# Attention steps and expert logits in a new order: a macaron block (experts, memory attention, experts) on one core

## The diff under test

In each attention step: TensorE's order is new (first half of the key and value projection ahead of the residual; rates straight behind the projection they need; second hidden layer before the new state; the four gate products spread singly; logit products of the chunk before between keys and queries). VectorE, ScalarE and GpSimd follow that order: the x statistics are taken ahead of the gradients, the convolutions of queries come first, the gates are read one by one, the AB scan stands ahead of the last two gate reads, the softplus addition is a function of its own. ScalarE loads one table set for Exp and Ln at a named point, and the set for Silu and Tanh at another. The second half of the next x waits for the squared keys and no more for their sum. The last step is written out as a function of its own. In the experts the logits of four tiles are computed with the gate weights as the stationary operand in column tiles of 32, the fifth tile as before; the result is copied and turned, later in the pair.

```diff
...
             def shifted_logits(g):
-                dve.wait_ge(logits_done, g + 1)
-                v.tensor_copy(lg[:], ps[:, 5, 0:PT * E].rearrange("p (i e) -> p i e", e=E)).then_inc(lg_copied, 1)
+                dve.wait_ge(lg_turned, g + 1)
+                v.tensor_copy(lg[:, 0:PT - 1, :],
+                              ps[:, 5, P:2 * P].rearrange("p (i w) -> p i w", w=GATE_COLS)[:, :, 0:E])
+                v.tensor_copy(lg[:, PT - 1, :], ps[:, 5, 2 * P:2 * P + E]).then_inc(lg_copied, 1)
                 dve.wait_ge(lg_copied, g + 1)
...
-                if i == 1 and not last:
-                    low_piece(g + 1, UP[0], f)
+                if i == 1 and f and not last:
+                    low_piece(g + 1, UP[0], f - 1)
...
+            def logits_along(g):
+                act.wait_ge(logits_done, g + 1)
+                s.copy(along[:], ps[:, 5, 0:P]).then_inc(lg_along, 1)
...
                     pe.wait_ge(lg_copied, g)
-                for j in range(PT):
-                    for k in range(KH):
-                        last = mm(ps[:, 5, j * E:(j + 1) * E], normedT[:, k, j * P:(j + 1) * P], t["gate_w"][:, k, :],
-                                  start=(k == 0), stop=(k == KH - 1))
+
+                for k in range(KH):
+                    for j in range(PT - 1):
+                        mm(ps[j * GATE_COLS:(j + 1) * GATE_COLS, 5, 0:P], t["gate_c"][:, k, :],
+                           normedT[:, k, j * P:(j + 1) * P], start=(k == 0), stop=(k == KH - 1))
+                for k in range(KH):
+                    last = mm(ps[:, 5, 2 * P:2 * P + E], normedT[:, k, (PT - 1) * P:PT * P], t["gate_c"][:, k, 0:E],
+                              start=(k == 0), stop=(k == KH - 1))
                 last.then_inc(logits_done, 1)
+
+            def turn_logits(g):
+                pe.wait_ge(lg_along, g + 1)
+                nc.tensor.transpose(ps[:, 5, P:2 * P], along[:], t["ident"][:]).then_inc(lg_turned, 1)
...
+                        if i == 1 and f == 2 and k == 0:
+                            turn_logits(g)
...
-            def prep(c, very_first):
+            def query_decay(c, very_first):
                 pool.wait_ge(ab_ready, c + 1)
                 pool.wait_ge(q_conv, TAPS * c + TAPS)
                 if not very_first:
                     pool.wait_ge(pre2_made, c)
                 g.tensor_tensor(QAB[:], Q[:], AB[:], ALU.mult).then_inc(qab_ready, 1)
+
+            def mix(c, very_first):
+                pool.wait_ge(ab_ready, c + 1)
+                if not very_first:
+                    pool.wait_ge(state_made, c)
...
-                    prep(c + 1, False)
-                if not last:
+                    query_decay(c + 1, False)
+                    mix(c + 1, False)
                     residual(c, par, 0)
                 output_power(c, 1)
                 if last:
                     return
+                residual(c, par, 1)
                 if norm_too:
                     hidden(c + 1, 1 - par, False)
-                residual(c, par, 1)
...
+            def convolve_first(c, par):
+                for lane in (Q, raw_q, conv_q, q_conv), (KV[par], raw_kv, conv_kv, kv_conv):
+                    for n in range(1, TAPS - 1):
+                        tap(c, lane, n)
+
             def convolve(c, par):
-                lanes = [(KV[par], raw_kv, conv_kv, kv_conv), (Q, raw_q, conv_q, q_conv)]
-                for n in range(1, TAPS - 1):
-                    for lane in lanes:
-                        tap(c, lane, n)
-                tap(c, lanes[0], TAPS - 1)
-
+                tap(c, (KV[par], raw_kv, conv_kv, kv_conv), TAPS - 1)
...
-            def decay_scans(c):
+            def decay_scans(c, first):
                 dve.wait_ge(carry_ready, c + 1)
+                if not first:
+                    dve.wait_ge(qab_ready, c)
...
+            def step(c, par, first, norm_too=True):
+                split_turned(c + 1)
                 if first:
-                    decay_scans(c)
+                    decay_scans(c, True)
                 else:
                     slope_of(c)
                     output_mean(c - 1, 1)
                     residual(c)
+                    softplus(c, par)
                     gated_output(c - 1, 1 - par, 1)
                 gradient_norms(c, par)
+                if norm_too:
+                    stats_of(c + 2)
+                if first:
+                    softplus(c, par)
                 thetas(c, par)
                 gradients(c, par)
-                if norm_too:
-                    stats_of(c + 2)
-                if not last:
-                    convolve(c + 1, 1 - par)
-                if not last:
-                    convolve_rest(c + 1)
+                convolve_first(c + 1, 1 - par)
                 decayed_hidden(c)
-                if not last:
-                    momentum_scans(c + 1)
+                convolve(c + 1, 1 - par)
+                convolve_rest(c + 1)
+                gates(c + 1, 1 - par, (0,), first)
+                momentum_scans(c + 1)
                 second_scores(c, par)
-                if not first:
-                    logits(c - 1)
-                if not last:
-                    carry_scans(c + 1, False)
-                    gates(c + 1, 1 - par, (0, 1), first)
-                    memory_scans(c + 1, False)
-                    gates(c + 1, 1 - par, (2, 3), first)
-                    ends(c + 1, 1 - par, first)
-                    decay_scans(c + 1)
-                if last:
-                    earlier_marks(c)
-                output_mean(c, 0)
+                carry_scans(c + 1, False)
+                gates(c + 1, 1 - par, (1,), first)
+                memory_scans(c + 1, False)
+                decay_scans(c + 1, False)
+                gates(c + 1, 1 - par, (2, 3), first)
+                ends(c + 1, 1 - par, first)
                 if norm_too:
                     keys(c + 1, 1 - par, False)
-                if not last:
-                    scores(c + 1)
-                    key_norms(c + 1, 1 - par)
+                output_mean(c, 0)
+                scores(c + 1)
+                if not first:
+                    logits(c - 1)
+                key_norms(c + 1, 1 - par)
                 gated_output(c, par, 0)
...
-            def thetas(c, par, first):
+            def magnitudes(c, par, first):
                 act.wait_ge(gate_read, 4 * c + 4)
                 if not first:
                     act.wait_ge(t_sum, c)
                 s.activation(theta_log[:], GATES[par][:, :, H:], ACT.Abs).then_inc(t_abs, 1)
+
+            def exponentials(c):
                 act.wait_ge(t_abs, c + 1)
                 s.activation(theta_log[:], theta_log[:], ACT.Exp, scale=-1.0).then_inc(t_exp, 1)
+
+            def logarithms(c):
                 act.wait_ge(t_exp, c + 1)
                 s.activation(theta_log[:], theta_log[:], ACT.Ln, bias=1.0).then_inc(t_ln, 1)
+
+            def softplus_table():
+                s.preload_act_table_set("natural_log_exp_and_others")
+
+            def silu_table():
+                s.preload_act_table_set("silu_and_others")
...
+            def step(c, par, first, load=True, final=False):
+                turned(c + 1, False, load)
                 if not first:
                     hidden_turned(c, par, first)
                 gradients(c)
                 if first:
-                    thetas(c, par, True)
-                if not last:
-                    kv_projection(c + 1)
+                    softplus_table()
+                    magnitudes(c, par, True)
+                    exponentials(c)
+                    logarithms(c)
+                    silu_table()
+                kv_projection(c + 1)
+                q_projection(c + 1, False)
                 if not first:
                     result_turned(c - 1, 0)
-                if not last:
-                    last_tap(c + 1, 1 - par, first)
-                    q_projection(c + 1, False)
+                query_tap(c + 1, False)
+                sigmoids(c + 1, False)
                 if not first:
                     result_turned(c - 1, 1)
-                if not last:
-                    sigmoids(c + 1, False)
-                if last:
-                    second_hidden(c)
-                else:
-                    new_state(c, par)
-                    second_hidden(c)
-                    new_turned(c + 1)
-                    rates(c + 1, False)
-                    new_gram(c + 1)
-                if not first:
-                    logits(c - 1)
+                keep_rates(c + 1, False)
+                last_tap(c + 1, 1 - par, first)
+                second_hidden(c)
+                momentum_rates(c + 1)
                 if load:
                     normalise(c + 2)
+                new_state(c, par)
+                new_turned(c + 1)
+                softplus_table()
+                new_gram(c + 1)
                 retrieve(c)
                 output_norms(c, first, 0)
```

(189 more changed lines are left out.)

83 lines of the change are left out of this document (44 added, 39 removed).

## The program it belongs to

```python
def ffn(x):                                   # 8 experts, at most 320 tokens each, 8192 tokens of 256
    logits = tokens @ gate_w
    probs = softmax(logits); expert_idx = argmax(probs)
    ...
    h = relu(expert_input @ w1[e]); expert_output = h @ w2[e]
    out = probs of the chosen expert * expert_output, back at the token's place

def attention(hidden):                        # batch 8, 1024 tokens, chunks of 128
    k, v, q = (causal_dwconv(hidden @ W.T, ...) for each)
    alpha = (sigmoid(hidden @ aW.T + ab) * 0.1).mean(-1)
    eta = (sigmoid(hidden @ eW.T + eb) * 0.9 + 0.05).mean(-1)
    theta = (softplus(hidden @ tW.T + tb) * LR).mean(-1)
    for c0 in range(0, S, CHUNK):             # the state goes from chunk to chunk
        g = gradient of |silu(k W1') W2' - v|^2 at the state before the chunk, clipped
        # inside a chunk, token by token: Sm = eta Sm - theta g; Wm = (1 - alpha) Wm + Sm
        outs.append(silu(q W1t) W2t)
    out = (retrieved @ Wo.T), RMS-normed, * norm_g
    return out * (hidden @ gW.T + gb)

x = x + 0.5 * ffn(layernorm(x))
x = x + attention(layernorm(x))
return x + 0.5 * ffn(layernorm(x))
```

## Where the time went without the edit

| what | value |
| --- | --- |
| time, median of 3 runs | 821.44 us (820.77 to 825.47) |
| time of the profiled execution | 821.37 us |
| span of its profile | 819.4 us |
| TensorE (PE) busy | 693.9 us, 85% |
| VectorE (DVE) busy | 598.7 us, 73% |
| ScalarE (ACT) busy | 448.3 us, 55% |
| GpSimd (POOL) busy | 241.3 us, 29% |
| mean granted TensorE clock | 0.918 of full speed |

### One profiled run, no edit

How to read it: one execution, slowest core, us unless ns; L and a number is a source line. 1 busy time by engine, 2 the same in 40 slices (tenths; PEclk the granted TensorE clock), 3 DMA queues, 4 the chain that set the end, 5 groups by cost and what they waited for, 6 DMA issues and landing times. The chain is left out here.

```text
span 819.4 us, 15661 instructions
## 1 busy us (share of the span) xinstructions
PE 693.9 (85%) x5689; PEld 605.1 (74%) x5689; DVE 598.7 (73%) x1361; ACT 448.3 (55%) x1103; POOL 241.3 (29%) x201
## 2 busy tenths in 40 slices
PE   5459899996878989899898998989948269999996
PEld 2148899995667778788787886878837148999995
DVE  0859776861799888898788987887765658877851
ACT  1515456560557686665866668666462425556550
POOL 0053511204304071340713407133061043612202
PEclk9759999998999999999898999989979558999998
DMA  8939824422301022040220403103011714715300
GB/s 338 419 133 334 283 74 172 166 69 84 103 2 52 1 70 87 14 142 2 86 72 26 129 2 102 56 2 103 2 44 60 256 46 155 259 61 188 122 14 33
DMA packets 58227, 89.30 MB, mean 109 GB/s; under 512 B 6960, under 2 KB 49072, under 8 KB 58032
## 3 DMA queue, kind: packets, MB, share of 16 engines
q1 hardware_dynamic: 46176, 70.28, 24.6%
q0 software_dynamic: 3840, 10.49, 3.9%
q10 hardware_dynamic: 8144, 7.61, 3.0%
HBM read 74.73 MB, written 22.02 MB: 118 GB/s over the span
## 5 line engine op out<-in xcount | busy, mean ns | idle before, releaser
L635 PE MATMUL ps<-moe_normedT_high,weights_high_up 128*128 128x320 f32 x256 | 85.6, 334 | 6.9 <-DVE moe_normedT_low L460 5.0
L636 PE MATMUL ps<-moe_normedT_low,weights_high_up 128*128 128x320 f32 x256 | 82.7, 323 | 0.0
L637 PE MATMUL ps<-moe_normedT_high,weights_low_up 128*128 128x320 f32 x256 | 82.5, 322 | 0.0
L1108 POOL TENSOR_TENSOR att_o_rs<-att_o_mean,minus_half 128x4 f32<-128x4 f32 x16 | 17.2, 1076 | 209.5 <-DVE att_o_mean L1360 209.5
L488 DVE SCALAR_TENSOR_TENSOR moe_hidden_low<-ps,moe_hidden_high 128x256 fp32r<-128x256 f32 x128 | 54.1, 423 | 32.8 <-ACT moe_hidden_high L598 28.3
L635 PE MATMUL ps<-weights_high_down,moe_hidden_high 128*128 128x256 f32 x256 | 73.3, 286 | 0.0
L637 PE MATMUL ps<-weights_high_down,moe_hidden_low 128*128 128x256 f32 x256 | 71.4, 279 | 0.0
L636 PE MATMUL ps<-weights_low_down,moe_hidden_high 128*128 128x256 f32 x256 | 71.4, 279 | 0.0
L576 ACT CAST weights_high_down<-weights_raw_down 128x256 fp32r<-128x256 f32 x96 | 35.1, 406 | 44.9 <-DMA weights_raw_down<-in_w 31.4
L635 PEld LDWEIGHTS ps<-moe_normedT_high,weights_high_up 128*128 128x128 f32 x256 | 51.3, 200 | 10.0 <-DVE moe_normedT_low L460 4.5
L597 ACT ACTIVATE moe_shared<-ps 128x64 f32<-128x64 f32 x128 | 28.9, 225 | 50.8 <-PE ps L637 45.9
(11 more groups left out here) (298 smaller groups left out, 2097.0 us busy)
## 6 DMA issues: line engine op xcount, KB each, us to landing
weights_raw_up<-in_w SPq DMA_DIRECT2D x16, 1024.0 KB, 10.3
weights_raw_down<-in_w SPq DMA_DIRECT2D x16, 1024.0 KB, 9.6
first_xt<-in_xT SPq DMA_DIRECT2D x8, 1024.0 KB, 7.7
weights_rows<-x SPq DMA_DIRECT2D x8, 1024.0 KB, 5.5
out_x<-weights_rows SPq DMA_DIRECT2D x8, 1024.0 KB, 4.4
weights_rows<-x ACTq DMA_DIRECT2D x7, 1024.0 KB, 5.7
weights_rows<-x SPq DMA_DIRECT2D x2, 512.0 KB, 4.4
weights_raw_up<-in_w_x SPq DMA_DIRECT2D x1, 768.0 KB
```

What stands on the lines that cost most here:

```text
L635: mm(dst, high_l, high_r, start=start, stop=False)
L636: mm(dst, high_l, low_r, start=False, stop=False)
L637: return mm(dst, low_l, high_r, start=False, stop=stop)
L1108: g.tensor_tensor(o_rs[:, n], o_mean[:, n], t["minus_half"][:, n], ALU.pow).then_inc(o_rs_ready, 1)
```

## Timing with the edit

Run time went down by 2.3%.

The changed kernel takes 805.95 us (median of 10 runs, 801.08 to 808.23), against 825.45 us for the kernel before (820.77 to 829.89) in the same comparison: a ratio of 0.9765, 95% interval 0.9731 to 0.9798. It is 2.35% faster, about 19.4 us; 24 us had been forecast, and 797 us.

A forecast was written before the change was run, and what follows sets the result against it. TensorE was taken as the limit in attention and experts. From 821 us, 20 us off for attention, 3 us added for the tanh and 8 us off for experts gave 796 us; predicted 797 us, range 785 to 810 us.

The forecast's parts named there:

- The experts, 8 us: Expert logits: 20 products of a pair take 2.29 us, forecast 1.3 us; 1.0 us saved in each of eight pairs.
- The attention, 20 us less 3: Attention steps: 20 us saved by less idle time and less slow clock, less 3 us charged for tanh waits.
- 3.3 us in each of six steps: Attention, turning of the next x: 2.3 us less idle and about 1 us less slow clock per step.
- 0.5 us for the tanh: Attention: rate products straight behind their projection may wait for the tanh; charged in each of six steps, 3 us.
- The idle time, "2.3 us less": Attention: TensorE's waits of 1.85 us for P1 and 0.83 us for key norms shrink by 2.3 us a step.
- the clock, "about 1 us": Attention, work behind the wait for the next x: about 1 us less slow clock in each of six steps.
- Fewer table loads save ScalarE work off the path: Attention, ScalarE: fewer table loads save work off the path; given no time in the sum.
- The slower ending (837 us): Attention: TensorE waits for ScalarE's state copies, keep and eta, 4 us more in each of six steps; chance of slower 0.05.
- TensorE's feared waits for ScalarE's state copies: Attention: the new order makes TensorE wait for these copies, part of 4 us more in each of six steps.

## Review

### Why the prediction was right, and where its sum was not

The forecast was 797 us in a range of 785 to 810 us and 0.85 for faster by over 1%; 805.95 us and 2.35% are what it allowed. The main cause of the gain: in the attention TensorE no longer waits for VectorE's P1 and the key norms before it turns the next x, and stays at the full granted clock through a plain step, one without the branch back of TensorE's loop (48.57 us instead of 51.1); and in the experts the logits take half their time. Timed alone, the experts' part gave 8.2 us, which leaves some 11 us of the 19 us to the attention. With VectorE's AB scan put back alone the kernel took 820.17 us, a ratio of 0.9958 to the kernel before instead of 0.9765, so some 16 of the 19 us hang on that scan's new place. The parts do not add up: without that place the rest of the attention's new order would lose (0.9958 / 0.9901 = 1.006 beside the experts' part alone).

- **The experts, 8 us: right in the sum, not by pair.** The forecast was 1.0 us in each of eight pairs. With the experts' part alone the kernel took 816.31 us, ratio 0.9901, 8.2 us less. The logits with the gate weights as the stationary operand take 1.04 us where they took 2.15, and the turn takes a part of that back: a steady pair lost 0.76 us (33.19 to 32.43). The sum was met with some luck, since the second pair of the last stage fell from 36.19 to 33.12 us, which nothing had forecast.

- **The attention, 20 us less 3: too much by about 6.** The whole change less the experts is a ratio of 0.9863, 11 us. The step of the sum that failed is "3.3 us in each of six steps", less 0.5 us for the tanh: it took all steps as alike. In the two traces four of the six intervals between the momentum rates gave 11.1 us together, as the forecast had it (4 x 2.8 us), but the other two took 8.8 us back, and the six gave 2.3 us where 17 had been forecast. Those two contain TensorE's branch back to the head of its loop. There it stood still for 2.85 and 2.75 us for nothing that the profile names, while a packet of its instructions was fetched, and then ran at the lower clock, so they took 56.12 and 54.01 us where the plain ones took 48.4 to 49.2. With that loop written as straight code the ratio was 0.968, with the loop shifted by a step 0.9662, 7 and 8.5 us less than the change as it stands. That makes 0.968 / 0.9901 = 0.978, 18 us for the attention with straight code, the size that had been forecast.

- **Luck in the total.** In the traces the attention gave 7.7 us, of which 5.4 us lie outside the six intervals, in its beginning and its last step, where the forecast had nothing; without them the kernel would have taken about 811 us, just outside the range (an estimate: 805.95 + 5.4). With straight code the six intervals gave 13.2 us (305.04 to 291.81) and the rest 4.8 us, so that match is in part luck too.

- **Why the kernel before did not show this.** It fetched its loop again as well (46 packets of instructions, as after), but TensorE then had to wait behind the branch for P1 and the norms in any case. As straight code the kernel before took a ratio of 1.0039: nothing to gain. The change took away the wait, and what lay under it came to light. Its trace has the same in it: from the end of the hidden product to the first turn of hid, behind the next x, it was 6.2 us at a head of step with the branch (390.16 to 396.37 us) and at one without (441.07 to 447.27 us). With VectorE's AB scan put back in the changed kernel, the longer wait (2.66 us) stood ahead of the branch, and TensorE stood still behind it for another 2.40 us. TensorE's timeline in the kernel before, at the head of step 3, with the branch:

```profile
389.15 1.01 PE L1795 MATMUL ps<-att_state,weights_raw_down 64*128 64x64 f32 x16
392.67 3.91 PE L1708 MATMUL ps<-ident,weights_rows 128*128 128x128 f32 x16 [2.51 <-DVE att_P L1311]
396.37 1.70 PE L1804 MATMUL ps<-ident,att_hid 128*128 128x128 f32 x7
```

- **The idle time, "2.3 us less": wrong; the clock, "about 1 us": too small.** A plain step had 51.10 - 47.55 = 3.55 us without a product before, and has 48.57 - 44.97 = 3.60 us now. The waits for the next x (2.68 us) and for the copied logits (0.80 us) went; waits for the gradients (2.03 us), for the read logits (1.18 us) and for the tanh (0.38 us) came. The whole 2.5 us came from the clock: the same 422 products take 44.97 us at a granted clock of 1.00 and took 47.55 us at 0.93. Three of six intervals before were at 0.97, with 46.2 to 46.4 us of products in two of them, so over the steps the clock gave some 2 us and not 2.5. The turns of x, of hid, and the outputs, which stood behind the wait, show it piece by piece: 0.93 us for the turns of hid where it was 1.70. The total had come out near the truth for the wrong reason.

- **The new wait for the gradients** had not been seen. VectorE now takes the x statistics (3.6 us) ahead of them. And one addition of that chain takes 1.76 us in each of six steps where before the change it took 0.17 us, in each of the six at a time when GpSimd is at a multiplication (rows at the end): 1.6 x 6 = 9.5 us of the 13.3 us that VectorE's busy time grew. What that addition costs the kernel was not tried alone. With the statistics put back alone the kernel took 809.37 us, a ratio of 0.9816: no better, since TensorE waited 2.00 us for VectorE's second scores instead, and its clock in the plain step was 0.97. VectorE's work, 44.8 of 48.6 us, is what stands behind either wait.

- **"Fewer table loads save ScalarE work off the path": wrong in part.** They were close to the path. At the head of the last step, which has no next x to turn, TensorE waited 6.15 us for tanh(pre) before, while ScalarE went through three table loads; now it waits 1.27 us. In a plain step before, the tanh was ready at 447.07 us, and TensorE took it at 447.27. From the end of the last hidden product to the next expert logits it was 88.9 us and is 84.9: 4.0 us that the forecast did not have. How much of the 4.9 us at that place is owed to the loads and how much to the order was not measured apart.

TensorE's first turns there, in the kernel before and in the changed one:

```profile
600.20 1.73 PE L1804 MATMUL ps<-ident,att_hid 128*128 128x128 f32 x7 [6.15 <-ACT att_bend L1565]
...
595.40 1.73 PE L1887 MATMUL ps<-ident,att_hid 128*128 128x128 f32 x7 [1.27 <-ACT att_bend L1623]
```

The timeline of ScalarE at the head of the last step in the kernel before:

```profile
593.24 1.28 ACT L1544 ACT_TABLE_LOAD   x1
594.54 0.63 ACT L1544 ACTIVATE att_theta_log<-att_theta_log 128x512 f32<-128x512 f32 x1
595.18 1.28 ACT L1546 ACT_TABLE_LOAD   x1
596.48 0.63 ACT L1546 ACTIVATE att_theta_log<-att_theta_log 128x512 f32<-128x512 f32 x1
597.01 0.64 ACT L1556 ACTIVATE att_dpre<-ps 128x256 f32<-128x256 f32 x2
597.67 1.28 ACT L1564 ACT_TABLE_LOAD   x1
598.97 0.60 ACT L1564 ACTIVATE att_hid<-ps 128x512 f32<-128x512 f32 x1
```

The same place in the changed kernel:

```profile
592.05 1.28 ACT L1604 ACT_TABLE_LOAD   x1
594.17 0.60 ACT L1622 ACTIVATE att_hid<-ps 128x512 f32<-128x512 f32 x1 [0.84 <-PE ps L1878]
```

Before, ScalarE reached the silu only after its loads, long after TensorE's product (594.05 us); after, it waits for TensorE.

- **The slower ending (837 us)** was not near. TensorE's feared waits for ScalarE's state copies did not come, and the tanh cost 0.38 us in a step, against the 0.5 us charged.

### What to carry to other kernels

A wait that is taken away may have been covering something that never showed: here the fetching of a loop's code, at each branch back. Look at where the engine branches relative to its waits. Here a wait behind the branch hid the fetch and one ahead of it did not, and a long loop whose instruction packets show that it is fetched again is worth one try as straight code or shifted by a step. Sum a forecast over the first and the last step as well, and check it stage by stage: a total can be met by gains that were not in the sum. Compare busy times at the same granted clock before calling a gain saved idle time; here, where two engines were both over 90% busy in the plain step, putting one group of work back only moved a wait.

### What the runs showed of the hardware that was not expected

- Instructions come in packets of 16 KB. A TensorE loop of two steps, some 1690 products and weight loads, was fetched again in each iteration in one place (46 packets) and not in another (35), and at each branch back of the first kind TensorE was idle for 2.75 or 2.85 us, unless a wait behind the branch covered it.
- The granted clock of a whole step was 1.00 with a single wait of 2.03 us and smaller ones elsewhere, and 0.93 with waits of 1.85 and 0.83 us close together; the time without a product was the same within 0.05 us. It is not fixed by the waits alone: in the kernel before another step had waits of 1.86 and 1.56 us at the same place and a clock of 0.97, and in the kernel with TensorE's loop as straight code one step of four had the same waits as its neighbours and a clock of 0.97, and took 50.14 us where they took 48.81 and 48.58.
- A VectorE addition on 128x8 values took 1.76 us in six steps of the changed kernel and 0.17 us in the same steps before. In all six it began 0.2 us behind the start of a multiplication of SBUF operands on GpSimd, in one of them from 353.02 to 354.94 us; before, that multiplication had ended earlier (at 353.38 us, the addition at 355.86). Timelines of the two engines in the changed kernel, and of VectorE in the kernel before:

```profile
353.01 0.15 DVE L1363 TENSOR_TENSOR att_n<-att_nsum,att_KNORM 128x8 f32<-128x8 f32 x1
353.20 1.76 DVE L1365 TENSOR_TENSOR att_n<-att_n 128x8 f32<-128x8 f32 x1
...
353.02 1.92 POOL L1104 TENSOR_TENSOR att_hid_m<-att_hid,att_ENDS 128x1024 f32<-128x1024 f32 x1
...
355.86 0.17 DVE L1333 TENSOR_TENSOR att_n<-att_n 128x8 f32<-128x8 f32 x1
```

  The Trainium skill ("SBUF — State Buffer", SBUF: two separate sides) says that a VectorE operation with two SBUF inputs and a GpSimd operation that reads SBUF share a port pair as an exclusive lock, so that the later one waits for the whole of the other. The trace agrees: both ended within 0.02 us of each other.
